# The first output projection of a tile group moved between the third and fourth pair of the next one

## The chip, the cores and the metric

The kernel runs on one core of one Trainium2 chip. The metric is device time in microseconds (us), median of several runs; a profile is one more execution, recorded instruction by instruction. Engines are called PE (TensorE matmul), PEld (its weight load), DVE (VectorE), ACT (ScalarE), POOL (GpSimd) and SP (SyncE, which issues most transfers here).

## The reference, cut to what matters

32 batches of 128 tokens with 128 features. First a retention block adds to x, then a mixture of 16 experts with the two best per token. The change lies in the second part:

```
scores = x2n @ router_w.T + router_bias          # x2n: layer norm of x + retention
topv, topi = top_k(scores, 2); weights = softmax(topv)
mag  = x2n @ bank_mag[e];  freq = x2n @ bank_freq[e]
hidden = tanh(mag) * cos(softplus(freq) + 0.1 + bank_phase[e])
out_e  = hidden @ bank_down[e]                   # 256 -> 128, the "down projection"
out = weighted sum of the two, RMS norm, * norm_w;   result = x2 + out
```

## The kernel before, in words

Until about 160 us the retention part runs, and tokens are sorted by expert into rows in device memory (`routed_rows`). Then comes the tile loop, in which the change lies, and from about 333 us the results are gathered, normalised and added.

A tile is 128 rows of one expert. There are 80 tiles, in `NTG` = 10 groups of `TG` = 8. A group has four pairs (of two tiles) and two halves (of four tiles, `QUAD`). `tiles_loop` runs T = 0 to 11; each engine has a function `tiles(T, par)` that lists by hand what it does in iteration T, and engines are held together by semaphores alone. An iteration does the first part of group T and the second part of group T - 1 (`first` and `last` say which of them exist):

- SP: `load_rows(T)` (L402; from T = 4 on behind the scatters of group T - 4, whose buffer it fills) and the experts' weights into `wst`, pair by pair (L391), each behind the matmuls that last used the buffer.
- PE: `turn_x` (L560) transposes four tiles of rows; `mag_freq(T, p)` (L575) does the 16 matmuls of pair p into one of two pairs of PSUM banks, so that the third pair waits for tanh and relu of the first; `down(T-1, h)` (L584) does the 16 matmuls of half h from `hb[h]`, after a wait for `hid_done`; `table` loads the experts' numbers into registers.
- ACT: `take_x` (L719) copies the transposed rows, `tanh` (L713), `sine` (L724), `logarithm` (L730), `take_outputs` (L737) copies the projection out of PSUM to `ob` (which is in rowb for every second group). A function table is loaded by hand before the first tanh (L742) and before the logarithms (L763).
- DVE: `relu` (L1109), `magnitude` (L1118), `add_softplus` (L1129, the addition of the logarithm), `whole_turns` (L1135), `whole_turns_off` (L1141), `hidden` (L1146, writes hb). Between the addition for half 0 of group T - 1 and hb of half 0 its order is: addition 0, rounding 0, subtraction 0, relu 0, addition 1, relu 1, rounding 1, subtraction 1, hb 0. The second and third relu follow later, the third and fourth relu each behind their tanh.
- POOL: `scatter_outputs(T, h)` (L1303), four indirect transfers for each half from `ob` into `expert_outputs`, behind ACT's copy of that half. From T = 3 on the rows are those of a second table, and group 3 starts behind all scatters of group 2.

So the logarithm of group T, taken at the end of iteration T, is used on DVE in iteration T + 1, and the projection of group T is at the end of iteration T + 1.

Of the kernel before, what the change touches and what calls it, by code (L numbers as in the profile page):

```python
# [24 lines left out]
E = 16  # L25
# [77 lines left out]
def wait(eng, sem, value):  # L103

    if not isinstance(value, int) or value > 0:
        eng.wait_ge(sem, value)


def build(nc, x, ctx_in, router_w, router_bias, bank_mag, bank_freq, bank_phase, bank_down, norm_w,
# [17 lines left out]
    with ExitStack() as st:  # L127
        def sb(name, cols, dt=F32, parts=P):
            return st.enter_context(nc.sbuf_tensor(name, [parts, cols], dt))
# [62 lines left out]
        te_i, tb_i = sb("te_i", NT, I32), sb("tb_i", NT, I32)  # L192
# [92 lines left out]
        def table(eng, t, T, max_val):  # L285

            _, values = nc.values_load_multi_w_load_instructions(
                t[0:1, bass.ds(T * TG, TG)], engines=[eng.engine], min_val=0, max_val=max_val,
                skip_runtime_bounds_check_because="the table is made of sums of counts, and capped where it is written")
            return values  # L290
# [10 lines left out]
        def t_in(T, lo, hi):  # L301
            return not isinstance(T, int) or lo <= T < hi
# [130 lines left out]
        def _(pe):  # L433
# [62 lines left out]
            def turn_xln(R):  # L496
                pe.wait_ge(s["xln_done"], GRP * R + GRP)
                for b in range(GRP):
                    mm = pe.transpose(P_X2[:, b * P:(b + 1) * P], xln[:, b * P:(b + 1) * P], identity)
                mm.then_inc(s["xln_turned"], 1)  # L500

            def logits(R):
                pe.wait_ge(s["xln_copied"], R + 1)
                wait(pe, s["posb_done"], R)
                if R == R_EARLY + 1:
                    pe.wait_ge(s["cnt_taken"], 1)
                for b in range(GRP):
                    mm = pe.matmul(P_LG[:, b * E:(b + 1) * E], xlnT[:, b * P:(b + 1) * P], rwT[:, :], start=True, stop=True)  # L508
                mm.then_inc(s["logits_done"], 1)

            def positions(R):


                pe.wait_ge(s["sel_done"], R + 1)
                pe.wait_ge(s["macc_copied"], R + 1)
                if R in (R_EARLY, NG - 1):
                    pe.matmul(P_CNT, ones_b[:, :], macc[:, :], start=True, stop=False)
                    for b in range(GRP):
                        pe.matmul(P_CNT, ones_b[:, :], msel[:, b * E:(b + 1) * E], start=False, stop=(b == GRP - 1))
                pe.matmul(P_POS, before_b[:, :], msel[:, :], start=True, stop=False)  # L520
                for b in range(GRP - 1):
                    pe.matmul(P_POS[:, (b + 1) * E:].rearrange("p (b e) -> p b e", e=E), ones_b[:, :],
                              msel[:, b * E:(b + 1) * E].unsqueeze(1).to_broadcast([P, GRP - 1 - b, E]), start=False, stop=False)
                pe.matmul(P_POS.rearrange("p (b e) -> p b e", e=E), ones_b[:, :],
                          macc[:, :].unsqueeze(1).to_broadcast([P, GRP, E]), start=False, stop=True).then_inc(s["pos_done"], 1)
# [28 lines left out]
            def turn_x(T, par, h):  # L554

                pe.wait_ge(xt_in[T % 4][h], 64 * (T // 4) + 64)
                wait(pe, s["xt_copied"], 2 * T + h)
                for i in range(QUAD):
                    t = QUAD * h + i
                    mm = pe.transpose(P_XT[:, i * P:(i + 1) * P], xt[T % 4][:, t * ROW:t * ROW + P], identity)  # L560
                mm.then_inc(s["xt_turned"], 1)

            def mag_freq(T, p):

                m = PAIRS * T + p
                q, h = p % 2, p // 2
                wait(pe, s["tanh_done"], m - 1)
                wait(pe, s["relu_done"], m - 1)
                pe.wait_ge(s["xt_copied"], 2 * T + h + 1)
                pe.wait_ge(w_staged[p], 32 * T + 32)  # L570
                for i in range(2):
                    for k in range(2):
                        for c in range(2):
                            w = (2 * i + k) * H + c * P
                            mm = pe.matmul(ps[:, 2 * q + k, (2 * i + c) * P:(2 * i + c + 1) * P], wst[p][:, w:w + P],  # L575
                                           xtT[h][:, (2 * q + i) * P:(2 * q + i + 1) * P], start=True, stop=True)
                mm.then_inc(s["mf_done"], 1)

            def down(T, h, experts):
                pe.wait_ge(s["hid_done"], 2 * T + h + 1)  # L580
                wait(pe, s["o_copied"], 2 * (T - 1) + h + 1)
                for i in range(QUAD):
                    for c in range(2):
                        mm = pe.matmul(P_DOWN[h][:, i * P:(i + 1) * P], hb[h][:, (2 * i + c) * P:(2 * i + c + 1) * P],  # L584
                                       wdn[:, bass.ds(experts[QUAD * h + i] * (2 * P) + c * P, P)], start=(c == 0), stop=(c == 1))
                mm.then_inc(s["down_done"], 1)
# [3 lines left out]
            def tiles(T, par):  # L590
                first, last = t_in(T, 0, NTG), t_in(T, 1, NTG + 1)
                if first:
                    mag_freq(T, 0)
                    if T == 0:
                        positions(NG - 2)
                    turn_x(T, par, 1)
                    if T == 0:
                        turn_xln(NG - 1)
                        pe.wait_ge(s["x2_done"], B)
                    mag_freq(T, 1)  # L600
                    mag_freq(T, 2)
                    if T == 0:
                        logits(NG - 1)
                    if T == T_EARLY - 1:
                        turn_phase(1, NT1, NT2)
                        pe.wait_ge(s["tab_ready"], 2)
                    mag_freq(T, 3)
                if t_in(T, 0, NTG - 1):
                    turn_x(T + 1, 1 - par, 0)
                if T == 0:  # L610
                    positions(NG - 1)
                if last:
                    old = table(pe, te_i, T - 1, E - 1)
                    down(T - 1, 0, old)
                    down(T - 1, 1, old)
            tiles_loop(pe, tiles)


        @block.scalar
        def _(act):  # L620
# [100 lines left out]
            def sine(T, par, h):  # L721
                cols = slice(h * QUAD * H, (h + 1) * QUAD * H)
                act.wait_ge(s["theta_done"], 2 * T + h + 1)
                act.activation(rr[par][:, cols], rr[par][:, cols], ACT.Sin, scale=float(-TWO_PI)).then_inc(s["sin_done"], 1)  # L724
# [7 lines left out]
            def take_outputs(T, par, h):  # L732
                act.wait_ge(s["down_done"], 2 * T + h + 1)
                if par == 1:
                    act.wait_ge(rows_scattered[0], 16 * GRP * K * NG // 2)
                wait(act, o_scattered[par][h], 8 * QUAD * (T - par))
                act.copy(ob[par][:, h * QUAD * P:(h + 1) * QUAD * P], P_DOWN[h]).then_inc(s["o_copied"], 1)  # L737

            def tiles(T, par):
                first, last = t_in(T, 0, NTG), t_in(T, 1, NTG + 1)  # L740
                if first or last:
                    act.preload_act_table_set("silu_and_others")  # L742
                if T == 0:
                    normalise(NG - 1)
                if first:
                    take_x(T, 1)
                    tanh(T, par, 0)
                if T == 0:
                    take_xln(NG - 1)
                if last:  # L750
                    sine(T - 1, 1 - par, 0)
                if first:
                    tanh(T, par, 1)
                    tanh(T, par, 2)
                if last:
                    sine(T - 1, 1 - par, 1)
                if first:
                    tanh(T, par, 3)
                if t_in(T, 0, NTG - 1):
                    take_x(T + 1, 0)  # L760
                if first:

                    act.preload_act_table_set("natural_log")  # L763
                    logarithm(T, par, 0)
                    if T == 0:
                        copy_rows(NG - 1)
                    logarithm(T, par, 1)
                if last:
                    take_outputs(T - 1, 1 - par, 0)
                    take_outputs(T - 1, 1 - par, 1)  # L770
            take_x(0, 0)
            tiles_loop(act, tiles)
# [577 lines left out]
```

## Time and profile before

| | |
|---|---|
| median of 3 runs | 368.46 us (366.49 to 374.3) |
| the profiled execution | 368.14 us |
| its span, first to last instruction | 366.4 us |
| mean granted TensorE clock | 0.873 |
| busy: PE, DVE, ACT, POOL | 252.6, 275.3, 225.0, 233.1 us |

The span is shorter than the time by what lies around the instructions. A wait is put down to whichever releaser came last. Busy shares are averages over three stages, of which the tile loop is one.

### The profile page before, as it was taken

The numbers are of one execution on the slowest core, as the hardware profiler recorded it, in microseconds if no ns is written. First come the engines' busy times: TensorE is split into PE (matmuls) and PEld (weight loads), VectorE is DVE, ScalarE is ACT, GpSimd is POOL, SyncE is SP. The second block draws the span as 40 slices with busy tenths as digits, with TensorE's granted clock in tenths as the row PEclk, the third lists the DMA queues.
The fourth block names the chain that finished last, engine by engine and source line by source line (L and its number), as shares of the span: only waits on it lengthen the run. The fifth ranks groups of instructions, "written<-read, shape, count | busy, mean of one in ns | idle before, by whom it ended". The sixth has DMA issues, their size and how long they took to land.

```text
span 366.4 us, 11684 instructions
## 1 busy us (share of the span) xinstructions
PE 252.6 (69%) x4171; PEld 231.7 (63%) x4171; DVE 275.3 (75%) x744; ACT 225.0 (61%) x454; POOL 233.1 (64%) x224
## 2 busy tenths in 40 slices
PE   0069878787889879649867699899898897510000
PEld 0058767776777768548867698899797796510000
DVE  6168986987787688852799979989988989601971
ACT  1126464764565656416884899999899899321750
POOL 0166336287878687756875658858888878872344
PEclk9999998998796988966989899999999999665555
DMA  8723765677674852465772648577687686104996
GB/s 265 170 65 96 205 174 176 182 214 208 195 213 133 232 170 98 142 206 166 244 242 96 202 157 257 152 277 231 191 280 210 212 305 187 33 29 137 232 209 110
DMA packets 66520, 66.89 MB, mean 183 GB/s; under 512 B 7551, under 2 KB 47777, under 8 KB 66464
## 3 DMA queue, kind: packets, MB, share of 16 engines
q1 hardware_dynamic: 58688, 55.54, 50.8%
q0 software_dynamic: 7776, 10.61, 11.4%
q8 instruction: 34, 0.56, 0.6%
q14 instruction: 22, 0.18, 0.2%
HBM read 31.30 MB, written 14.39 MB: 125 GB/s over the span
## 4 chain that ended last, share of the span: by engine, by line
PE 34%; issue 17%; POOL 13%; DVE 11%; DMA 11%; SPq 7%; ACT 6%; POOLq 0%; DVEq 0%; ACTq 0%
POOL expert_outputs L1303 10%; PE ps L475 9%; PE ps L575 5%; DMA ca<-expert_outputs 5%; PE ps L455 4%; PE ps L584 3%; PE ps L493 3%; PE ps L447 2%; PE ps L446 2%; PE ps L508 2%; DMA expert_outputs<-rowb,xt 2%; PE ps L489 1%; SPq L391 1%; DMA xt<-routed_rows 1%; DMA xa<-in_x 1%
## 5 line engine op out<-in xcount | busy, mean ns | idle before, releaser
L575 PE MATMUL ps<-xtT,wst 128*128 128x128 f32 x640 | 83.2, 288 | 9.2 <-ACT turned L713 3.8
L1268 POOL DMA_INDIRECT routed_rows<-rowb,slots x64 | 67.6, 1057 | 34.1 <-issue 27.2
L575 PEld LDWEIGHTS ps<-xtT,wst 128*128 128x128 f32 x640 | 78.9, 202 | 11.7 <-ACT masked L713 5.1
L629 ACT COPY turned<-ps 32x128 f32<-32x128 f32 x128 | 32.8, 256 | 47.3 <-PE ps L447 45.9
L584 PE MATMUL ps<-wdn,hb 128*128 x320 | 41.4, 289 | 10.4 <-DVE hb L1146 9.0
L584 PEld LDWEIGHTS ps<-wdn,hb 128*128 128x128 f32 x320 | 39.2, 203 | 12.5 <-issue 12.5
L475 PE MATMUL ps<-turned 128*128 128x128 f32 x256 | 41.0, 310 | 6.8 <-issue 6.4
L1245 POOL TENSOR_TENSOR rstd<-ve,halfneg 128x8 f32<-128x8 f32 x11 | 18.5, 1681 | 36.8 <-DVE ve L833 22.0
L475 PEld LDWEIGHTS ps<-turned 128*128 128x128 f32 x256 | 35.4, 214 | 8.4 <-issue 6.9
L1303 POOL DMA_INDIRECT expert_outputs<-rowb,xt x24 | 29.2, 1218 | 10.0 <-issue 7.0
L1109 DVE SCALAR_TENSOR_TENSOR ca<-ps,phT 128x512 f32<-128x512 f32 x40 | 27.3, 682 | 10.7 <-PE ps L575 9.5
L1303 POOL DMA_INDIRECT expert_outputs<-ob,xt x24 | 27.8, 1159 | 11.6 <-issue 6.7
L877 DVE TENSOR_TENSOR masked<-ps,cst 128x512 f32<-128x512 f32 x32 | 22.0, 688 | 9.0 <-PE ps L475 8.7
L493 PE MATMUL ps<-turned,masked 128*32 128x32 f32 x1024 | 27.0, 207 | 2.4 <-issue 2.1
L489 PE MATMUL ps<-masked,turned 128*32 128x32 f32 x768 | 24.0, 205 | 3.3 <-issue 3.3
L1303 POOL DMA_INDIRECT expert_outputs<-rowb x16 | 20.2, 1262 | 8.5 <-issue 4.3
L493 PEld LDWEIGHTS ps<-turned,masked 128*32 128x32 f32 x1024 | 22.8, 118 | 4.0 <-issue 3.9
L1141 DVE TENSOR_TENSOR ca<-turn,ca 128x1024 f32<-128x1024 f32 x20 | 24.5, 1225 | 0.7
L1303 POOL DMA_INDIRECT expert_outputs<-ob,products x16 | 21.3, 1331 | 4.9 <-issue 4.9
L713 ACT ACTIVATE turned<-ps 128x1024 f32<-128x1024 f32 x20 | 20.5, 1024 | 6.0 <-PE ps L575 4.5
L637 ACT ACTIVATE xn<-xa,shift,rstd 128x128 f32<-128x128 f32 x32 | 13.9, 485 | 16.6 <-DVE shift L838 16.4
L855 DVE TENSOR_TENSOR turned<-ps,cst 128x512 f32<-128x512 f32 x32 | 21.8, 681 | 2.2 <-PE ps L452 2.1
(141 smaller groups left out, 619.0 us busy)
## 6 DMA issues: line engine op xcount, KB each, us to landing
wst<-wmf SPq DMA_DIRECT2D x80, 256.0 KB
turned<-in_v_blocks SPq DMA_DIRECT2D x32, 256.0 KB, 3.2
xt<-routed_rows SPq DMA_DIRECT2D x48, 66.0 KB
xa<-in_x SPq DMA_DIRECT2D x8, 256.0 KB, 3.4
masked<-in_ctx SPq DMA_DIRECT2D x16, 128.0 KB, 3.8
cs<-in_ctx SPq DMA_DIRECT2D x32, 64.0 KB, 3.4
masked<-expert_outputs SPq DMA_DIRECT2D x8, 256.0 KB, 3.4
ca<-expert_outputs SPq DMA_DIRECT2D x8, 256.0 KB, 3.7
```

What stands on the lines that cost most here:

```text
L475: mm = pe.matmul(SC[par][:, c * P:(c + 1) * P], kT[par][:, c * P:(c + 1) * P], qT[i].rearrange("p (g s) -> p g s", g=4)[:, :, c * CHUNK:(c ...
L489: pe.matmul(o[c], qT[i][:, g * P + c * CHUNK:g * P + (c + 1) * CHUNK], state[i][:, (c - 1) * 32:c * 32], start=True, stop=False)
L493: mm = pe.matmul(o[c], sm[par][:, cols], vx[i][:, cols], start=(c == 0), stop=True)
L575: mm = pe.matmul(ps[:, 2 * q + k, (2 * i + c) * P:(2 * i + c + 1) * P], wst[p][:, w:w + P], xtT[h][:, (2 * q + i) * P:(2 * q + i + 1) * P] ...
L584: mm = pe.matmul(P_DOWN[h][:, i * P:(i + 1) * P], hb[h][:, (2 * i + c) * P:(2 * i + c + 1) * P], wdn[:, bass.ds(experts[QUAD * h + i] * (2 ...
L629: ins = act.copy(qT[i][rows, g * P:(g + 1) * P], PQ[rows, :])
L855: dve.tensor_tensor(kT[i % 2].rearrange("p (c j t) -> p c j t", c=CHUNKS, j=JH), PK.rearrange("p (c t) -> p c t", c=CHUNKS).unsqueeze(2).t ...
L877: dve.tensor_tensor(sm[par].rearrange("p (g js) -> p g js", g=4), SC[par].rearrange("p (g js) -> p g js", g=4), cst[:, C_CAUSAL:C_CAUSAL + ...
L1109: dve.scalar_tensor_tensor(out=rr[par][:, p * 2 * H:(p + 1) * 2 * H].rearrange("p (c k) -> p c k", c=4), in0=ps[:, 2 * (p % 2) + 1, :].rea ...
L1141: dve.tensor_tensor(quad(rr[par], h), turn[h][:, :], quad(rr[par], h), ALU.subtract).then_inc(s["theta_done"], 1)
L1268: pool.indirect_dma_start(xg, bass.IndirectOffsetOnAxis(ap=slots[R % 2][:, c:c + 1], axis=0), rowbs[R % 2][:, c * ROW:(c + 1) * ROW], None ...
L1303: pool.indirect_dma_start(yg, bass.IndirectOffsetOnAxis(ap=xt[T % 4][:, t * ROW + P:t * ROW + P + 1].bitcast(I32), axis=0), ob[par][:, t * ...
```

## The change

On PE, `down(T - 1, 0)` and the `table` load for it go from behind `turn_x(T + 1, 0)` to between `mag_freq(T, 2)` and `mag_freq(T, 3)`. On ACT, `take_outputs(T - 1, ., 0)` goes from behind the logarithms to between `sine(T - 1, ., 1)` and `tanh(T, ., 3)`. The second half stays where it was. No instruction is new.

```diff
@@ tensor engine, tiles(T, par)
                     mag_freq(T, 2)
                     if T == 0:
                         logits(NG - 1)
+                if last:
+                    old = table(pe, te_i, T - 1, E - 1)
+                    down(T - 1, 0, old)
+                if first:
                     if T == T_EARLY - 1:
                         turn_phase(1, NT1, NT2)
                         pe.wait_ge(s["tab_ready"], 2)
@@
                 if T == 0:
                     positions(NG - 1)
                 if last:
-                    old = table(pe, te_i, T - 1, E - 1)
-                    down(T - 1, 0, old)
                     down(T - 1, 1, old)
@@ scalar engine, tiles(T, par)
                 if last:
                     sine(T - 1, 1 - par, 1)
+                    take_outputs(T - 1, 1 - par, 0)
                 if first:
                     tanh(T, par, 3)
@@
                 if last:
-                    take_outputs(T - 1, 1 - par, 0)
                     take_outputs(T - 1, 1 - par, 1)
```

## Rows read from the trace of the kernel before

**Rows 1.** The page: busy time by engine, and the chain that ended last.
```profile
PE 252.6 (69%) x4171; PEld 231.7 (63%) x4171; DVE 275.3 (75%) x744; ACT 225.0 (61%) x454; POOL 233.1 (64%) x224
...
POOL expert_outputs L1303 10%; PE ps L475 9%; PE ps L575 5%; DMA ca<-expert_outputs 5%; PE ps L455 4%; PE ps L584 3%; PE ps L493 3%; PE ps L447 2%; PE ps L446 2%; PE ps L508 2%; DMA expert_outputs<-rowb,xt 2%; PE ps L489 1%; SPq L391 1%; DMA xt<-routed_rows 1%; DMA xa<-in_x 1%
```
**Rows 2.** Timeline of DVE in iteration 6: start, duration, instruction, idle before.
```profile
254.73 1.23 DVE L1129 SCALAR_TENSOR_TENSOR ca<-masked,ca 128x1024 f32<-128x1024 f32 x1 [0.47 <-issue]
...
262.22 1.22 DVE L1146 TENSOR_TENSOR hb<-masked,ca 128x1024 f32<-128x1024 f32 x1
```
**Rows 3.** Timeline of PE in iteration 6 and the start of 7.
```profile
259.66 3.91 PE L575 MATMUL ps<-xtT,wst 128*128 128x128 f32 x32 [0.33 <-ACT turned L713]
264.61 0.66 PE L560 MATMUL ps<-cst,rowb 128*128 128x128 f32 x4 [1.04 <-DMA rowb<-routed_rows]
265.48 3.83 PE L584 MATMUL ps<-wdn,hb 128*128 x32 [0.21 <-issue]
```
**Rows 4.** Timeline of ACT, end of iteration 5 and in iteration 6.
```profile
250.83 1.02 ACT L713 ACTIVATE masked<-ps 128x1024 f32<-128x1024 f32 x1 [0.19 <-PE ps L575]
...
253.64 2.00 ACT L730 ACTIVATE masked<-masked 128x1024 f32<-128x1024 f32 x2
...
263.61 1.02 ACT L713 ACTIVATE turned<-ps 128x1024 f32<-128x1024 f32 x1
```
**Rows 5.** Timeline of DVE: hb of group 0, first additions of groups 1, 2, 9.
```profile
190.52 1.23 DVE L1146 TENSOR_TENSOR hb<-turned,ca 128x1024 f32<-128x1024 f32 x1
...
200.69 1.21 DVE L1129 SCALAR_TENSOR_TENSOR ca<-masked,ca 128x1024 f32<-128x1024 f32 x1
...
215.62 1.23 DVE L1129 SCALAR_TENSOR_TENSOR ca<-turned,ca 128x1024 f32<-128x1024 f32 x1 [1.37 <-ACT turned L730]
...
308.31 1.23 DVE L1129 SCALAR_TENSOR_TENSOR ca<-masked,ca 128x1024 f32<-128x1024 f32 x1
```
**Rows 6.** Waits from 200 to 325 us: total, times, longest.
```profile
PE ps L560 <- DMA xt<-routed_rows: 2.0, 3, 1.0
...
PE ps L560 <- DMA rowb<-routed_rows: 1.0, 1, 1.0
```
**Rows 7.** The chain in order of time, last projections: start, duration, what.
```profile
314.57 1.23 DVE hb L1146
315.80 0.13 issue
315.93 6.38 PE ps L584 x32
```
**Rows 8.** Timeline of ACT: output copies of groups 7 and 9.
```profile
296.74 1.05 ACT L737 COPY rowb<-ps 128x512 f32<-128x512 f32 x2
...
319.75 0.58 ACT L737 COPY rowb<-ps 128x512 f32<-128x512 f32 x1 [4.00 <-PE ps L584]
```
**Rows 9.** Timeline of POOL: first scatters of groups 7 and 9.
```profile
298.16 1.82 POOL L1303 DMA_INDIRECT expert_outputs<-rowb  x1 [1.30 <-ACT rowb L737]
...
322.18 0.97 POOL L1303 DMA_INDIRECT expert_outputs<-rowb,xt  x1 [0.30 <-issue]
```
**Rows 10.** Timeline of PE in iterations 1 and 2.
```profile
186.68 5.47 PE L575 MATMUL ps<-xtT,wst 128*128 128x128 f32 x32 [2.82 <-ACT masked L713]
...
196.62 2.05 PE L584 MATMUL ps<-wdn,hb 128*128 x16 [2.25 <-DVE hb L1146]
...
205.69 3.43 PE L575 MATMUL ps<-xtT,wst 128*128 128x128 f32 x16 [3.02 <-ACT turned L713]
209.06 0.65 PE L464 MATMUL ps<-chosen,phase 16*128 16x56 f32 x4
```
**Rows 11.** PE by 2 us windows: width, busy (instructions), granted clock, DMA share, GB/s.
```profile
188.00:190.00 2.00, 2.00 (x12) 0.53 0.97 336
...
196.00:198.00 2.00, 1.38 (x12) 1.00 0.07 25
...
206.00:208.00 2.00, 2.00 (x11) 0.50 0.63 198
```

## The prediction, made before the changed kernel ran

> **What bounds the kernel now.** I read the page's busy shares and its chain of work first [rows 1]. No engine is full over the whole span. The reader is to see that the chain names PE, "issue" and POOL with its output scatters (L1303), so the place to look is the loop over ten groups of tiles (here: iteration T, T = 0 to 9, and iteration 10, which only drains), which runs from about 164 to 323 us.
>
> Then I laid the timelines of one iteration, T = 6, side by side [rows 2 to 4]. Their landmarks are: ACT starts the first logarithm of tile group 5 at 253.64; DVE starts adding it at 254.73; DVE finishes hb, the hidden values of half 0, at 262.22 + 1.22 = 263.44; PE starts the third pair's matmuls (`mag_freq(6, 2)`) at 259.66 and ends the fourth's at 259.66 + 3.91 = 263.57; ACT starts the fourth tanh at 263.61. The work that repeats closes like this: DVE's first addition to PE's third pair, 259.66 - 254.73 = 4.93 us; third and fourth pair 3.91; hand-over to ACT 0.04; fourth tanh to first logarithm 253.64 - 250.83 = 2.81 (tanh, `take_x`, table load); logarithm to DVE's addition 254.73 - 253.64 = 1.09. The sum is 12.78 us. The additions really come 13.24 us apart, (308.31 - 215.62) / 7 [rows 5]. The 0.46 between the two is mostly PE waiting at `turn_x` for rows from memory: four waits, 3.0 us in all [rows 6]. In that loop **the down projection of half 0 does not appear**: it runs after the fourth pair, beside ACT's tanh, copy, table load and logarithms.
>
> **The change, part by part.** Nothing is added or removed. Three things move, in iterations 1 to 9 (in iteration 10 there are no pairs and no logarithms, so both orders are the same).
>
> *PE: the 16 matmuls of `down(T-1, 0)` go ahead of the fourth pair*, with their wait for `hid_done`. What is queued behind that wait is the fourth pair, then `turn_x(T+1, 0)` and everything later on PE; waiting for it are ACT's fourth tanh, `take_x`, the table load and both logarithms, and behind those DVE's additions for this tile group. Is hb ready when PE gets there? The third pair ends about halfway through the 3.91, at 261.6; hb is ready at 263.44 [rows 2, 3]. So PE stands for 1.8 us and then still has 16 + 16 matmuls to do. 32 such matmuls take 3.83 us [rows 3]. hb cannot come sooner after the addition: between the two DVE runs its own queue without a gap (two additions, two roundings, two subtractions, two relus, one product), 263.44 - 254.73 = 8.71 us. So a new loop closes:
> - DVE from first addition to hb ready: 8.71
> - hand-over DVE to PE: 0.13 [rows 7]
> - down, half 0, and fourth pair: 3.83
> - hand-over to ACT 0.04, fourth tanh to first logarithm 2.81, logarithm to addition 1.09: 3.94
>
> Together 16.61 us, against 13.24 now: **+3.37 us for each iteration**. The other works fit beside it, by the same durations counted from the end m of a fourth pair. `turn_x`, `down(T-1, 1)` and the next two pairs are done by m + 6.8; DVE wants the first of these at m + 7.0. The third pair can start at m + 3.94 + 4.93 = m + 8.9 and is over by m + 10.8, before hb at m + 12.65. DVE then has over 4 us of slack per iteration, ACT more.
>
> The register loads of `table(...)` also move ahead of the fourth pair. They issue while PE waits for hb, so I cost them at nothing; without that wait they would cost at most the 0.21 us that PE shows before the projection now [rows 3].
>
> *ACT: the copy of half 0 (`take_outputs(T-1, 0)`) goes ahead of the fourth tanh.* A copy takes 0.53 us (1.05 for two) [rows 8]. It starts when the projection ends, and the fourth pair then takes about 1.9 us more, so it lies beside the matmuls: nothing. The same 0.5 us leaves the place behind the logarithms, where ACT now has slack: nothing either. Its own wait for older scatters of that buffer is met, as POOL falls behind no more (next).
>
> *POOL and SP.* The first four scatters of a tile group can start some 6.7 us before the last four (copies at m - 1.9 and m + 4.8). POOL's eight take (322.18 - 298.16) / 2 = 12.0 us [rows 9]; at 16.6 us a round it is never late. SP's row loads for a later tile group wait for scatters, so the four waits of [rows 6] go; but they are inside the 13.24, not the 16.61, so that gain is already counted. SP's load of the fourth pair's weights comes later with that pair's end, and the row loads queue behind it; both have a full round before they are used. At the end POOL now starts the last group at 322.18 although its first copy was done at 319.75 + 0.58 = 320.33; the usual lag is 298.16 - 296.74 - 0.57 = 0.85 [rows 8, 9]. Free of the backlog it starts 1.0 us earlier after that copy: **-1.0**.
>
> *The first two iterations.* At T = 1 the hidden values are ready at 191.75 [rows 5]. With the fourth pair's end 3.83 to 7.5 us after 191.88 (32 matmuls at full or at half clock; 16 took 3.43 in the half-clock stretch [rows 10]), the next addition falls between 199.7 and 203.3. Now it is at 200.69, because DVE is busy with the table until then. That is 0 to +2.6; nearest is the stretch right there, 32 matmuls in 5.47, which gives 201.3: **+0.6**. At T = 2 there is the phase transposition too (0.58): 8.71 + 0.13 + 3.83 + 0.58 + 3.94 = 17.19 against 215.62 - 200.69 = 14.93: **+2.3**.
>
> *Sum.* 0.6 + 2.3 + 7 x 3.37 (additions of groups 2 to 9) = 26.5; minus 1.0 = +25.5 us. The tail from the last addition on is as before. The profiled execution has a span of 366.4 and a time of 368.14 us; so 366.4 + 25.5 = 391.9, plus the 1.7 around it, 393.6. The median of the runs shown is 368.46, 0.3 above the profiled one. I say **394 us**, 6.9% more.
>
> **The clock is the unknown.** In a round PE would now stand still twice, about 2.0 us before the third pair and 1.8 us before the projection, with 2 us of work between. What the trace shows near this: after idle times of 2.82 and 3.02 us the granted clock fell to its lower level (0.5, that is 1.2 GHz) and 32 matmuls took 5.47 us, or 16 took 3.43; after one of 2.25 us it stayed at 1.00 and 16 took 2.05 [rows 10, 11]. Two idle times so close together the trace of this loop does not have. Bounds: nothing, or 5.47 - 3.83 = 1.64 us in each of 8 rounds, +13 us. The nearest row is the 2.25 us one, so I take nothing and keep +13 for the range. The Trainium skill (TensorE: Matmul & The Clock Gate, "A second HAM failure mode: psum-queue depth-cycling") tells of a kernel in which short idle times between groups of matmuls made the clock fall and rise again and again. The 2.25 us row speaks against that here, the pairing of gaps for it.
>
> **Rivals.**
>
> *A. The forecast:* PE waits for hb in each iteration and the clock stays up. 394 us, by itself 385 to 399.
>
> *B. The clock falls in most rounds,* just where the critical matmuls are: 394 + 13 = 407 us. For it: two gaps in 6 us. Against it: the 2.25 us gap.
>
> *C. PE does not wait* because hb is there in time, and only the 16 matmuls are put into the old loop: 4.93 + 3.91 + 1.95 + 3.94 = 14.73 us, +1.5 in each of 7 rounds, about +1.5 more at T = 2, less 1.0 at the end: 366.4 + 11 + 1.7 = 379 us. It needs hb 1.8 us earlier against the third pair than the rows show; nothing in DVE's queue makes it so.
>
> *D. Not slower:* POOL's backlog is what the end follows from (the chain gives its line more than any other [rows 1]), the early copy removes it, and PE's slack takes the 16 matmuls. Then the 3.0 us of row waits and the 1.0 at the end go, 368.1 - 4.0 = 364 us. It decides only if hb is ready by the end of the third pair and ACT can wait 1.9 us more for its fourth tanh; now ACT starts that tanh 0.04 us after the matmuls, so it has no such slack.
>
> **How the numbers follow.** A 0.60, B 0.24, C 0.08, D 0.08. The range has to hold A and B: from 384 to 408, which leaves C and D out, 16 in 100. About 2% is what a measurement of this kernel can tell from no change; that is 361 to 376. Slower by more holds A, B, C and a little is kept back for a mistake in them: 0.90; within 2%: 0.08; faster 0.02.
>
> **What would show it.** Right: additions (L1129, the first of a group) 16.6 us apart from T = 3 on; before each projection of half 0 PE idle for about 1.8 us, released by DVE hb; the fourth tanh 3.8 to 3.9 us behind hb's end instead of 0.2; no PE wait for rows; POOL idle between its fours, waiting for ACT's copies. Wrong: rounds of 14.7 (C) or under 13 (D); a clock of 0.5 to 0.8 in the rounds and 32 matmuls in over 5 us (B). What I may have missed is a way in which hb comes sooner when PE and ACT are late; DVE's queue would have to run in another order for that.

## The result, and the profile after

| | before | changed |
|---|---|---|
| median | 370.03 us (4 runs) | 396.49 us (4 runs, 395.57 to 397.42) |
| span of the profiled execution | 366.4 us | 394.5 us |
| mean granted TensorE clock | 0.873 | 0.851 |

The changed kernel is slower: ratio 1.078 (95% interval 1.0725 to 1.0836). The ratio leaves out executions of either kernel that ran longer at a lower granted clock, while the medians, here and below, hold them all. The forecast was 394 us, or 1.069 of 368.46; the time is inside the range of 384 to 408.

Where the 28.1 us of span arise is seen from DVE's first addition of each tile group, which repeats once a round (line numbers shift by two: L1131 is L1129 of before, L1148 is L1146). DVE of the changed kernel, start and duration, groups 0 to 9:

```profile
179.12 1.23 DVE L1131 SCALAR_TENSOR_TENSOR ca<-turned,ca 128x1024 f32<-128x1024 f32 x1 [0.65 <-ACT turned L732]
...
199.93 1.22 DVE L1131 SCALAR_TENSOR_TENSOR ca<-masked,ca 128x1024 f32<-128x1024 f32 x1 [0.43 <-ACT masked L732]
...
219.04 1.23 DVE L1131 SCALAR_TENSOR_TENSOR ca<-turned,ca 128x1024 f32<-128x1024 f32 x1 [1.37 <-ACT turned L732]
...
235.66 1.22 DVE L1131 SCALAR_TENSOR_TENSOR ca<-masked,ca 128x1024 f32<-128x1024 f32 x1 [1.49 <-ACT masked L732]
...
252.28 1.22 DVE L1131 SCALAR_TENSOR_TENSOR ca<-turned,ca 128x1024 f32<-128x1024 f32 x1 [1.29 <-ACT turned L732]
...
268.90 1.23 DVE L1131 SCALAR_TENSOR_TENSOR ca<-masked,ca 128x1024 f32<-128x1024 f32 x1 [1.49 <-ACT masked L732]
...
285.52 1.23 DVE L1131 SCALAR_TENSOR_TENSOR ca<-turned,ca 128x1024 f32<-128x1024 f32 x1 [1.49 <-ACT turned L732]
...
302.15 1.23 DVE L1131 SCALAR_TENSOR_TENSOR ca<-masked,ca 128x1024 f32<-128x1024 f32 x1 [1.55 <-ACT masked L732]
...
320.59 1.23 DVE L1131 SCALAR_TENSOR_TENSOR ca<-turned,ca 128x1024 f32<-128x1024 f32 x1 [1.55 <-ACT turned L732]
...
336.77 1.23 DVE L1131 SCALAR_TENSOR_TENSOR ca<-masked,ca 128x1024 f32<-128x1024 f32 x1 [1.01 <-ACT masked L732]
```

Five rounds in a row are 16.62 or 16.63 us (219.04 to 302.15), one is 18.44, the last 16.18. Before, the seven took 13.24 on average [rows 5]. The remainder of the span, from the last addition to the end, is 57.7 us against 58.1.

The chain of waits of the changed kernel inside one such round (start, duration, what) is the loop itself: matmuls, fourth tanh, `take_x`, table load, logarithm, DVE's queue up to hb, and the projection again.

```profile
263.17 1.80 PE ps L575 x16
...
265.92 0.58 ACT xtT L721
...
266.51 0.95 ACT L766
...
267.81 1.07 ACT masked L732
...
268.90 1.24 DVE ca L1131
...
276.38 1.24 DVE hb L1148
277.62 0.13 issue
277.75 2.05 PE ps L584 x16
279.80 1.80 PE ps L575 x16
```

POOL, with 10% the largest line of the chain before [rows 1], is down to 3% in all; it now waits for ACT, 39.8 us in 12 waits between 200 and 345 us.

### The profile page after: what moved, and what is told of

Its sections match the earlier page's. It is cut to its first block, busy times and chain, and to the rows that moved or that the text cites. A ratio compares the mean times of both kernels' runs of the same rounds, so it can differ in the third digit from the quotient of the medians.

```text
span 394.5 us, 11684 instructions
## 1 busy us (share of the span) xinstructions
PE 258.9 (66%) x4171; PEld 239.6 (61%) x4171; DVE 276.1 (70%) x744; ACT 225.7 (57%) x454; POOL 226.8 (57%) x224
## 4 chain that ended last, share of the span: by engine, by line
PE 35%; DVE 23%; issue 14%; ACT 10%; DMA 7%; SPq 5%; POOL 3%; DVEq 0%; POOLq 0%; ACTq 0%
PE ps L584 8%; PE ps L475 7%; PE ps L575 7%; DVE ca L1131 6%; DMA ca<-expert_outputs 5%; DVE turn L1137 4%; DVE hb L1148 3%; PE ps L455 3%; DVE ca L1111 3%; ACT L766 3%; PE ps L493 2%; PE ps L447 2%; PE ps L446 2%; PE ps L508 2%; ACT xtT L721 1%
## 5 line engine op out<-in xcount | busy, mean ns | idle before, releaser
L575 PE MATMUL ps<-xtT,wst 128*128 128x128 f32 x640 | 90.7, 302 | 24.7 <-ACT masked L715 13.3
L575 PEld LDWEIGHTS ps<-xtT,wst 128*128 128x128 f32 x640 | 85.8, 216 | 27.0 <-ACT masked L715 14.3
L584 PE MATMUL ps<-wdn,hb 128*128 x320 | 47.2, 310 | 18.9 <-DVE hb L1148 18.9
L584 PEld LDWEIGHTS ps<-wdn,hb 128*128 128x128 f32 x320 | 44.3, 222 | 21.2 <-issue 21.2
L1305 POOL DMA_INDIRECT expert_outputs<-rowb,xt x24 | 26.2, 1093 | 23.8 <-ACT rowb L739 18.0
L715 ACT ACTIVATE masked<-ps 128x1024 f32<-128x1024 f32 x20 | 20.4, 1022 | 15.8 <-PE ps L575 13.5
L1305 POOL DMA_INDIRECT expert_outputs<-rowb x16 | 18.5, 1156 | 16.6 <-ACT rowb L739 8.8
L1305 POOL DMA_INDIRECT expert_outputs<-ob,products x16 | 18.8, 1177 | 14.4 <-ACT ob L739 7.9
L493 PE MATMUL ps<-turned,masked 128*32 128x32 f32 x1024 | 25.0, 203 | 1.2 <-issue 1.2
L726 ACT ACTIVATE ca<-ca 128x1024 f32<-128x1024 f32 x20 | 21.0, 1050 | 2.7 <-DVE ca L1143 2.6
```

What stands on the lines that cost most here:

```text
L493: mm = pe.matmul(o[c], sm[par][:, cols], vx[i][:, cols], start=(c == 0), stop=True)
L715: act.activation(th[par][:, p], ps[:, 2 * (p % 2):2 * (p % 2) + 2, :], ACT.Tanh, scale=float(np.pi)).then_inc(s["tanh_done"], 1)
L1305: pool.indirect_dma_start(yg, bass.IndirectOffsetOnAxis(ap=xt[T % 4][:, t * ROW + P:t * ROW + P + 1].bitcast(I32), axis=0), ob[par][:, t * ...
```

## The experiments

**The PE part alone.**

```diff
 # changed kernel, ACT
                     sine(T - 1, 1 - par, 1)
-                    take_outputs(T - 1, 1 - par, 0)
@@
+                    take_outputs(T - 1, 1 - par, 0)
                     take_outputs(T - 1, 1 - par, 1)
```

> Projection of half 0 ahead of the fourth pair on PE as in the changed kernel, but its copy on ACT back behind the logarithms. My theory (the loop DVE to hb, projection, fourth pair, fourth tanh, table load, logarithm is closed on PE by the wait and the 16 matmuls): rounds stay 16.6 us, time 394 to 397 us. Rival (ACT's early copy, waiting for the projection, is what holds the fourth tanh): rounds back to 13.2 to 14.7, time 368 to 380 us.

Measured: 394.33 us, ratio to before 1.076 (1.068 to 1.084); five of the seven rounds 16.6 us. The early copy is not what holds the loop: without it the loss is the same.

**The ACT part alone.**

```diff
 # kernel before, ACT
                     sine(T - 1, 1 - par, 1)
+                    take_outputs(T - 1, 1 - par, 0)
@@
-                    take_outputs(T - 1, 1 - par, 0)
                     take_outputs(T - 1, 1 - par, 1)
```

> Kernel before, with the copy of half 0 ahead of the fourth tanh, the projection still behind turn_x. My theory, from the rows of before: the projection ends about 2.8 us after the fourth pair, the copy 0.6 us later, so the fourth tanh starts 3.3 us later and a round takes 12.8 + 3.3 = 16.1 us: 390 to 394 us. Rival (the copy has slack on ACT wherever it stands): 364 to 370 us.

Measured: 392.04 us, ratio 1.068 (1.060 to 1.075). The copy is not free in every place: put ahead of the fourth tanh while its projection comes late, it holds that tanh by itself. ACT and PE of this kernel:

```profile
265.76 0.59 ACT L737 COPY ob<-ps 128x512 f32<-128x512 f32 x1 [3.17 <-PE ps L584]
266.24 1.03 ACT L713 ACTIVATE masked<-ps 128x1024 f32<-128x1024 f32 x1
```
```profile
258.03 5.47 PE L575 MATMUL ps<-xtT,wst 128*128 128x128 f32 x32 [2.83 <-ACT masked L713]
263.34 0.60 PE L560 MATMUL ps<-cst,products 128*128 128x128 f32 x4
263.77 3.74 PE L584 MATMUL ps<-wdn,hb 128*128 x32
```

The round at T = 3 takes 18.25 us, those at T = 4 to 8 take 17.0 instead of the 16.1 expected, the last 16.1. Two terms differ in the round shown. The fourth tanh starts 2.74 us behind the end of the pairs (266.24 - 263.50), which is 2.70 more than the 0.04 of before, where 3.3 was expected. And after an idle time of 2.83 us the two pairs took 5.47 us instead of 3.91, at a mean granted clock of 0.69: 12.78 + 2.70 + 1.56 = 17.04. So in the changed kernel the two moves belong together: the copy lies beside the fourth pair's matmuls only because the projection came ahead of them.

**The wait alone,** with the projection where it was.

```diff
 # kernel before, PE
                         pe.wait_ge(s["tab_ready"], 2)
+                    if last:
+                        pe.wait_ge(s["hid_done"], 2 * (T - 1) + 1)
                     mag_freq(T, 3)
```

> Kernel before, with nothing moved but a wait of PE for hb of half 0 ahead of the fourth pair. My theory: 8.71 + 0.13 + 1.95 + 3.94 = 14.7 us a round, 1.5 above before, about 380 us; the other 1.9 of the 3.4 us is the 16 matmuls themselves. If the matmuls' place were the whole cost: 368. If the wait were: 396.

Measured: 376.28 us, ratio 1.028 (1.020 to 1.036). DVE's additions:

```profile
257.07 1.23 DVE L1131 SCALAR_TENSOR_TENSOR ca<-masked,ca 128x1024 f32<-128x1024 f32 x1 [1.55 <-ACT masked L732]
...
271.83 1.22 DVE L1131 SCALAR_TENSOR_TENSOR ca<-turned,ca 128x1024 f32<-128x1024 f32 x1 [1.55 <-ACT turned L732]
```

That is a round of 14.76 us against the 14.73 of the sum expected. So the 3.4 us that the change adds to a round are 1.5 for waiting and 1.9 for the 16 matmuls behind the wait. The total is 4 us under the expectation, because at T = 2 the interval was 14.76, nothing above before, where the same sum for rival C has one more 1.5, and the span up to the first addition was 2.4 us shorter in that execution.

**hb sooner.** The changed kernel, with DVE's product for half 0 ahead of the rounding and subtraction of half 1.

```diff
 # changed kernel, DVE
                     relu(T, par, 1)
+                if last:
+                    hidden(T - 1, 1 - par, 0)
@@
                     whole_turns(T - 1, 1 - par, 1)
                     whole_turns_off(T - 1, 1 - par, 1)
-                    hidden(T - 1, 1 - par, 0)
```

> Changed kernel with DVE's product hb of half 0 moved ahead of the rounding and subtraction of half 1 (right behind the second relu). My theory: hb is ready 7.1 instead of 8.7 us after the first addition (it then waits for ACT's sine), a round takes 7.1 + 0.13 + 3.83 + 3.94 = 15.0 us, time about 383 us. Rival (the clock or PE's amount of work sets the round): no change, 396 us.

Measured: 380.08 us, ratio 1.034 (1.027 to 1.042): over half of the loss is gone by moving one DVE instruction. The profiled execution took 385 us, 5 more than the median. In it three rounds of seven are 14.99 us, three 16.1, the last 15.6. PE in one of each, and DVE's product between them:

```profile
255.15 2.66 PE L575 MATMUL ps<-xtT,wst 128*128 128x128 f32 x16 [2.63 <-ACT masked L715]
257.61 3.01 PE L584 MATMUL ps<-wdn,hb 128*128 x16
...
271.26 2.05 PE L575 MATMUL ps<-xtT,wst 128*128 128x128 f32 x16 [2.63 <-ACT turned L715]
273.56 2.05 PE L584 MATMUL ps<-wdn,hb 128*128 x16 [0.24 <-DVE hb L1148]
```
```profile
272.19 1.23 DVE L1148 TENSOR_TENSOR hb<-masked,ca 128x1024 f32<-128x1024 f32 x1 [0.31 <-ACT ca L726]
```

In the second the projection waits 0.24 us for hb, which now waits for ACT's sine; in the first there is no wait at all, since the third pair, at the lower clock, ends after hb. All four longer rounds have such a third pair (3.52, 2.66, 3.00 and 3.36 us instead of 2.05). So in this execution, with the wait for hb nearly gone, the clock is on the path; one profile can't say how often the others have such rounds.

**Spare matmuls in PE's gaps,** first too many, then fewer.

```diff
 # changed kernel, PE; the first of the two runs had 16 and 12
+            def filler(n):
+                for i in range(n):
+                    pe.matmul(ps[:, 7, 280:376], identity, cst[:, 0:96], start=True, stop=True)
@@
                     mag_freq(T, 1)
+                    if T > T_EARLY:
+                        filler(10)
                     mag_freq(T, 2)
+                    if T > T_EARLY:
+                        filler(7)
```

> Changed kernel with 16 spare matmuls (128x96, into an unused part of PSUM) on PE ahead of the third pair and 12 ahead of the projection's wait, in iterations 4 to 9, so that PE idles less. They add work that the output does not use. My theory: the clock only matters where a low stretch reaches the projection or the fourth pair (one round in the changed kernel's profile, 1.8 us); rounds stay 16.6 us, all of them, time 394 to 396.5. Rival (the falling clock is a large part of the loss): 388 or less.

Measured: 400.34 us, ratio 1.087 (1.078 to 1.096), five rounds from T = 4 on, the first with spare matmuls, 17.85 us, the last 17.4. I had sized them wrongly: each matmul of the code is two instructions in the trace (the 16 of a pair or of a half are 8 in the code), and the 12 (24 instructions) took 2.82 us where 1.9 was to be filled, so that the projection was held by them.

```profile
259.82 2.82 PE L581 MATMUL ps<-cst 128*128 128x96 f32 x24
262.47 1.98 PE L588 MATMUL ps<-wdn,hb 128*128 x16
```

As a test of the clock this run decides nothing. The second:

> Changed kernel with fewer spare matmuls than in the run before (10 ahead of the third pair, 7 ahead of the projection's wait, in iterations 4 to 9), so that they end inside PE's two idle times of 2.6 and 1.9 us. They add work that the output does not use. My theory: rounds 16.6 us in all iterations, also where the changed kernel's profile had one of 18.4; time 393 to 396 against 396.5. Rival (clock as a large part of the loss): 388 or less.

Measured: 391.80 us (387.99 to 392.66), ratio 1.063 (1.055 to 1.071). PE in one round:

```profile
256.36 2.05 PE L575 MATMUL ps<-xtT,wst 128*128 128x128 f32 x16 [0.42 <-ACT masked L723]
258.25 1.70 PE L581 MATMUL ps<-cst 128*128 128x96 f32 x14
260.29 2.05 PE L588 MATMUL ps<-wdn,hb 128*128 x16 [0.33 <-DVE hb L1156]
```

Six rounds in a row are 16.61 or 16.62 us (from 218.21 to 317.92), and the third pair takes 2.05 us. The time is a little below the 393 to 396 expected, and the ratio a point and a half below that of the changed kernel, 1.063 against 1.078; the intervals just miss each other. Not all of that is the work of the spare matmuls, which stand in T = 4 to 9 alone. From the first addition of group 3 to that of group 9 this kernel took 99.24 us and the changed one 101.11: 1.9 us, half a point, nearly all of it the round of 18.44. Another 2.9 us lie at T = 1 and 2 (19.61 and 17.39 us instead of 20.81 and 19.11), where the kernels are the same and the lower clock happened to reach fewer of the matmuls on the path: at T = 2 the projection took 2.05 us here and 3.77 there. So the clock has a share in the loss, some five us of the 28 by the changed kernel's profile (1.3 and 1.9 us more at T = 1 and 2 than forecast, 1.8 in the round of 18.44). With a third pair that runs at full clock the rounds are still 16.62, so the clock is not the main cause.

**Two tries at a better kernel.** In the kernel before, the piece from the fourth tanh to the logarithm is in the loop too, and `take_x` is in that piece. Moved between the two logarithms:

```diff
 # kernel before, ACT
-                if t_in(T, 0, NTG - 1):
-                    take_x(T + 1, 0)
                 if first:
                     act.preload_act_table_set("natural_log")
                     logarithm(T, par, 0)
+                if t_in(T, 0, NTG - 1):
+                    take_x(T + 1, 0)
+                if first:
...
                     logarithm(T, par, 1)
```

> Kernel before, with ACT's take_x of half 0 moved from ahead of the table load to between the two logarithms. My theory: the loop loses the 0.59 us of the copy, and a late row transfer no longer holds the logarithm: rounds 12.4 to 12.8 instead of 13.2, time 361 to 365 against 367 to 368 before. Rival (ACT, 12.6 of 13.3 us busy, or POOL with 12.0 us a group is the bound): within 1% of before.

Measured: 367.45 us against 369.61, ratio 1.005 (1.001 to 1.009): no gain. Its rounds tell a part of why: four of the seven are 12.61 us, as expected, but one is 17.18. There PE stood for rows, and DVE behind it:

```profile
263.98 0.66 PE L560 MATMUL ps<-cst,rowb 128*128 128x128 f32 x4 [2.99 <-DMA rowb<-routed_rows]
264.84 5.42 PE L584 MATMUL ps<-wdn,hb 128*128 x32 [0.21 <-issue]
```
```profile
272.09 0.69 DVE L1110 SCALAR_TENSOR_TENSOR ca<-ps,phT 128x512 f32<-128x512 f32 x1 [4.43 <-PE ps L575]
```

This round is 4.57 us longer than the four: 2.99 for the rows, and 1.6 because the projections behind that wait ran at the lower clock (5.42 us instead of 3.83). The row loads wait for POOL's scatters of group 3, which used the same buffer. POOL issued them until 255.8 us. Before the first of them it had stood 3.45 us, until the scatters of group 2 had landed:

```profile
243.36 0.96 POOL L1304 DMA_INDIRECT expert_outputs<-rowb  x1 [3.45 <-DMA expert_outputs<-ob,products]
```
```profile
260.08 3.98 SPq L402 DMA_DIRECT2D rowb<-routed_rows  x8
```

POOL's 12.0 us a group are still under the 12.61 of a round, so by its own pace it does not fall further behind, but it catches up slowly. How much of its lateness comes from the 3.45 us was not tested. With the projection ahead of `turn_x` besides:

```diff
 # the same, PE
                     mag_freq(T, 3)
+                if last:
+                    old = table(pe, te_i, T - 1, E - 1)
+                    down(T - 1, 0, old)
                 if t_in(T, 0, NTG - 1):
                     turn_x(T + 1, 1 - par, 0)
@@
-                    old = table(pe, te_i, T - 1, E - 1)
-                    down(T - 1, 0, old)
                     down(T - 1, 1, old)
```

> The same, and PE's projection of half 0 behind the fourth pair but ahead of turn_x, where hb is ready and the rows get 1.9 us more to arrive. My theory: PE no longer waits for rows; rounds 12.2 to 12.6, time 359 to 364. Rival: turn_x 1.9 us later delays take_x, the next first pair and the first tanh, and gives it back: 366 or more.

Measured: 368.98 us, ratio 0.998 (0.994 to 1.003): no difference. Four rounds are 12.6 us, the others 13.2 to 16.6. What holds those was not tested.

**Row loads by halves.**

```diff
 # kernel before, SP
-                if T >= len(xt):
-                    wait_apart(sp, *((o, 8 * QUAD * (T - 2 - par)) for o in o_scattered[par]))
@@ load_rows
                 for i, base in enumerate(bases):
+                    if T >= len(xt) and i % QUAD == 0:
+                        wait_apart(sp, (o_scattered[par][i // QUAD], 8 * QUAD * (T - 2 - par)))
```

> Kernel before, with SP waiting for the scatters of half 0 before the row loads of half 0, and for those of half 1 only before the loads of half 1. The row loads that PE waits for start 6 us sooner. If POOL's backlog holds the loop only through the row loads: the 3.0 us of PE's row waits go, 1% faster, 363 to 366 against 367 to 369. Rival (the waits are hidden elsewhere): the same time.

Measured: 366.28 us against 368.77, ratio 0.997 (0.993 to 1.001): not told from no change, although four rounds in a row (T = 3 to 6) are 12.77 to 12.79 us, just the 12.78 that the prediction added up for the old loop without row waits; the next two are 14.7 and 13.5. Together with the moved `take_x`:

> Row loads by halves and take_x between the logarithms together. The latter alone gave rounds of 12.6 us except where a row wait of 3 us broke in (17.2) . Theory: with the rows there in time rounds are 12.6 throughout, time 360 to 364. Rival (POOL's 12.0 us a group and ACT's table loads bound it): 366 or more.

Measured: 364.23 us against 368.77, ratio 0.992 (0.989 to 0.996). This is the lowest time here, below the kernel before by less than 1%. Its rounds are 12.6 us up to T = 6, then 14.3, 13.5 and 12.9; PE waits there 3.7 us in all for weights (`wst`), a transfer behind the row loads on SP's queue. That this is the cause was not tested.

## Why the prediction was right, and where it missed

*The loop closed through the wait:* right. 8.71 + 0.13 + 3.83 + 3.94 = 16.61 us was forecast for a round, 16.62 measured, in five rounds in a row, and in six when the gaps were filled. The run with the wait alone and the run with hb sooner put both its parts to the test, and gave 14.76 for 14.73 us, and 14.99 for 15.0 in three rounds of seven.

*PE stands for hb ahead of the projection:* right; 1.87 us at T = 3 and 4, released by DVE hb, where 1.8 was forecast:

```profile
240.59 2.05 PE L575 MATMUL ps<-xtT,wst 128*128 128x128 f32 x16 [2.63 <-ACT turned L715]
244.51 2.05 PE L584 MATMUL ps<-wdn,hb 128*128 x16 [1.87 <-DVE hb L1148]
246.39 1.95 PE L575 MATMUL ps<-xtT,wst 128*128 128x128 f32 x16
```

*The copy and the register loads cost nothing:* right. For the copy the PE part alone shows it; the register loads end inside the wait, since the projection starts 0.13 us behind hb, as in the kernel before.

*POOL is late no more, and the row waits vanish:* right. No wait of PE for rows is left between 200 and 345 us. The first scatter of the last group starts 0.86 us behind the end of its copy, 1.0 us sooner than before, as forecast:

```profile
348.21 0.58 ACT L739 COPY rowb<-ps 128x512 f32<-128x512 f32 x1 [4.00 <-PE ps L584]
```
```profile
349.65 0.97 POOL L1305 DMA_INDIRECT expert_outputs<-rowb,xt  x1 [4.41 <-ACT rowb L739]
```

*The clock:* this step failed. I took "nothing" as the likeliest, from the 2.25 us gap [rows 10]. The gap before the third pair was 2.63 us, not the 2.0 I gave it, as the pairs ahead of it ended at m + 6.2 instead of m + 6.8; and the clock fell in five of seven rounds, T = 5 to 9:

```profile
257.20 3.47 PE L575 MATMUL ps<-xtT,wst 128*128 128x128 f32 x16 [2.63 <-ACT masked L715]
261.13 2.05 PE L584 MATMUL ps<-wdn,hb 128*128 x16 [0.45 <-DVE hb L1148]
...
307.08 2.96 PE L575 MATMUL ps<-xtT,wst 128*128 128x128 f32 x16 [2.63 <-ACT turned L715]
311.00 3.78 PE L584 MATMUL ps<-wdn,hb 128*128 x16 [0.96 <-DVE hb L1148]
```

In most of them it cost nothing: the slow third pair ended inside the time in which PE waited for hb anyway (the wait shrank from 1.87 to 0.45 us). Rival B had placed the low stretch on the critical matmuls in each round, at 1.64 us. That came true in one round, the 18.44 us one (+1.8), and at T = 1 and 2. The short idle times between groups of matmuls did make the clock go down and up again and again: with both filled, at T = 4 to 9, the granted clock stayed at 1.00. The Trainium skill (TensorE: Matmul & The Clock Gate, "A second HAM failure mode: psum-queue depth-cycling") tells of another kernel in which short idle times between groups of matmuls did this. This trace agrees, with five of seven rounds.

The pairing of two idle times, which the prediction held against the 2.25 us row, is not shown to be the reason. With hb sooner the second of them was 0.24 us or nothing, and the clock still fell in four of seven rounds, after 2.42 or 2.63 us before the third pair. That is one profile, so it is a hint and no proof.

*The first two iterations:* mis-sized for the same reason. The intervals between first additions grew by 20.81 - 18.94 = 1.9 (groups 0 to 1; before it was from 181.75 to 200.69) and 19.11 - 14.93 = 4.2 us (groups 1 to 2), where 0.6 and 2.3 were forecast. The forecast for T = 1 took 5.47 us for projection and fourth pair; they took 6.74 (189.25 to 195.99). At both places the projection ran at the lower clock. DVE's first addition of before, then PE of the changed kernel:

```profile
181.75 1.23 DVE L1129 SCALAR_TENSOR_TENSOR ca<-turned,ca 128x1024 f32<-128x1024 f32 x1 [0.65 <-ACT turned L730]
```

```profile
189.25 3.77 PE L584 MATMUL ps<-wdn,hb 128*128 x16 [2.38 <-DVE hb L1148]
192.82 3.17 PE L575 MATMUL ps<-xtT,wst 128*128 128x128 f32 x16
...
208.78 3.77 PE L584 MATMUL ps<-wdn,hb 128*128 x16 [0.80 <-DVE hb L1148]
```

*The sum:* +25.5 forecast, +28.1 measured. The terms are now +1.9, +4.2, +25.0 for seven rounds (7 x 3.37 = 23.6, plus 1.8 of clock, less 0.4 for the last), -0.4 for the tail, where the 1.0 gained at POOL is partly lost again behind it, and -2.6 from the part ahead of the changed iterations, which differs from one profiled execution to another (the first addition fell between 176 and 182 us in the kernels run here). That the forecast came so near is in part luck: the clock, which it put at nothing in the rounds, added about 5 us to the sum, and the 2.6 took back half of that.

*Rivals C and D* (PE does not wait; POOL's backlog is the bound) are refuted by the same rows. C needed hb ready when PE gets there, and with hb sooner it nearly was: rounds of 14.99 us, 0.26 over C's 14.73, where the clock did not fall. That its 380 us lie so near C's 379 is partly chance, as three rounds of its profile were 16.1. D asked whether freeing POOL helps; freed of the backlog, the changed kernel still took 16.6 us a round, and letting only the rows go early in the kernel before gave a ratio of 0.997, not told from no change.

## What to carry to other kernels

Before work is moved forward past other work on an in-order queue, compare when its input is ready with when the queue gets there, and then follow what stands behind it round the loop: here 16 matmuls were off the loop behind the fourth pair and on it in front, and they cost their wait (1.5 us) and their own length (1.9 us) in each round. Add up the closed loop in the old order first; here the sum for the old order, 12.78 us, was what the rounds took once the rows came early, and the sum for the new one met the rounds to a tenth of a microsecond wherever the clock stayed off the path. An engine that is freed elsewhere (POOL) gave the rounds nothing back. If an early result is wanted, move its producer as well: one DVE product placed sooner took back over half of the loss.

## What the runs showed of the hardware

In the changed kernel the idle time before the third pair was 2.63 us in each of seven rounds. In two of them the granted clock stayed at 1.00 and PE then stood 1.87 us for hb; in five it fell, for the third pair (2.96 to 3.68 us instead of 2.05) and in one also for the projection behind it (3.78). When it fell differed: in the round at T = 5 still in the idle time (0.91 from 256 to 257 us, 0.50 from 257 to 260), in the one at T = 8 a microsecond into the third pair (0.51 from 308 to 309, 0.50 until 314), and only there did it reach the projection. An idle time of 2.83 us, in the kernel with the ACT part alone, was followed by a slow pair in all seven rounds. Gaps of at most 0.84 and 1.79 us, in the kernel with the wait alone, left it at 1.00 from 215 to 312 us. With the gaps down to 0.42 and 0.33 us it was 1.00 from 218 to 332 us, and the five rounds at T = 4 to 8 were the same length. PE of the changed kernel in windows of 4 us (width, busy, clock), in a round that stayed up and in one that did not:

```profile
241.00:245.00 4.00, 2.13 (x19) 1.00 0.82 288
...
257.00:261.00 4.00, 3.47 (x16) 0.60 0.77 272
```
